# A mixture-of-experts layer on one core: the shared expert unscaled and gated at its output, tokens four to a partition, the last down product turned around

### What is the reference?

```python
g = jnp.einsum('bsd,edf->ebsf', h, Wg)
u = jnp.einsum('bsd,edf->ebsf', h, Wu)
expert_outs = jnp.einsum('ebsf,efd->ebsd', jax.nn.silu(g) * u, Wd)
expert_output = jnp.einsum('be,ebsd->bsd', gating_probs, expert_outs)
shared = jnp.einsum('bsf,fd->bsd', jax.nn.silu(h @ Sg) * (h @ Su), Sd)
sg = shared_gate_prob[:, :, None]
return (1.0 - sg) * expert_output + sg * shared      # and x is added to it
```

### What was edited?

- The shared expert's gate and up products both take plain x. Its output, in `y_ps`, is multiplied by the shared gate when it is complete (`scale_base`, DVE, into `base_t`, during expert 1); expert 1's down products then begin `y_ps` anew (they wait for `base_scaled`), and POOL adds `x_t` to `base_t` after its last preparation. DVE adds `base_t` to y at the end. `xs_nat`, its transposes and the splits of the shared expert's `xs` are gone, and the coefficient table has eight rows.
- Tokens lie four consecutive ones to a partition in x and in the output (2 KB pieces), so a 128-column block holds 32 tokens of each of four batches, and coefficients are applied through a four-dimensional view. x half 0 is issued from ACT's queue, Sg from SP's, in the order Sg, Su, x half 1, Sd.
- The first splits are shared out: x half 0 in two column halves (banks `y_ps[0]`, `h_ps[0]`), the shared weights' high parts between DVE and ACT, low parts between DVE and POOL. PE runs six zero matmuls, the transposes, two zero matmuls, then the first two units' gate and up products interleaved.
- Coefficients are computed by DVE after x_lo of half 1; POOL waits for them before it makes `x_t`.
- At the end y of half 0 is transposed inside the last unit, the last down product has `h_last` stationary, 128 tokens at a time, so it comes out token by token in `nat_ps`, and the transposes of y half 1 are added to the same banks. ACT and DVE copy one half each, and half 1 is stored by two DMAs, one from SP and one from ACT.
- The first routed expert and the last are written out, the loop has three passes over two experts.

```diff
-WARM_UP = 7
+WARM_UP = 6
+WARM_BETWEEN = 2
...
+        x_view = x.rearrange("b s d -> (b s) d").rearrange("(h p q) d -> h p q d", h=HALVES, q=NQ)
...
-            sp.dma_start(half(x_nat, 0), half(x_view, 0)).then_inc(x_loaded[0], DMA)
-            sp.dma_start(w_raw[0][:, UP, :, :], in_slices(Su)).then_inc(first_w_loaded[UP], DMA)
-            sp.dma_start(w_raw[0][:, DOWN, :, :], in_rows(Sd)).then_inc(first_w_loaded[DOWN], DMA)
-            sp.dma_start(half(x_nat, 1), half(x_view, 1)).then_inc(x_loaded[1], DMA)
+            sp.dma_start(w_raw[0][:, GATE, :, :], in_slices(Sg)).then_inc(first_w_loaded[GATE], DMA)
+            sp.dma_start(w_raw[0][:, UP, :, :], in_slices(Su)).then_inc(first_w_loaded[UP], DMA)
+            sp.dma_start(x_nat[:, 1, :, :], x_view[1]).then_inc(x_loaded[1], DMA)
+            sp.dma_start(w_raw[0][:, DOWN, :, :], in_rows(Sd)).then_inc(first_w_loaded[DOWN], DMA)
...
+                pool.tensor_tensor(tokens(xs[:, h, :]), tokens(x_t[:, h, :]), by_batch(c), ALU.mult)\
+                    .then_inc(xs_done, 1)
...
+            for h in range(HALVES):
+                pool.wait_ge(base_scaled, h + 1)
+                pool.tensor_tensor(base_t[:, h, :], base_t[:, h, :], x_t[:, h, :], ALU.add)\
+                    .then_inc(base_done, 1)
...
+            for i in range(2):
+                act.wait_ge(x_transposed, i + 1)
+                act.activation(x_hi[:, 0, i * HALF_N:(i + 1) * HALF_N], first_ps[i][:, 0:HALF_N], ACT.Copy)\
+                   .then_inc(x_hi_done, 1)
+            first_hi(GATE, 2, 4)
+            first_hi(UP, 0, 2)
...
+            def scale_base(h):
+                dve.wait_ge(down_done, NF * (h + 1))
+                c = sg_sb[:, h * HBATCH:(h + 1) * HBATCH]
+                dve.tensor_tensor(tokens(base_t[:, h, :]), tokens(y_ps[h][:, :]), by_batch(c), ALU.mult)\
+                   .then_inc(base_scaled, 1)
...
-                if k == UNITS - 2:
-
-                    dve.wait_ge(down_done, LAST + 1 - NF)
-                    dve.wait_ge(x_t_done, 1)
-                    dve.tensor_tensor(y_t[:, 0, :], y_ps[0][:, :], x_t[:, 0, :], ALU.add)\
-                       .then_inc(out_t_done, 1)
                 hidden(UNITS * E + k, k)
                 hidden_lo(UNITS * E + k - 1, (k - 1) % UNITS)
+                if k == UNITS - 2:
+                    dve.wait_ge(down_done, LAST + 1 - NF)
+                    dve.wait_ge(base_done, 1)
+                    dve.tensor_tensor(y_t[:, 0, :], y_ps[0][:, :], base_t[:, 0, :], ALU.add)\
+                       .then_inc(y0_ready, 1)
...
+                    if last and k == UNITS - 1:
+
+                        pe.wait_ge(y0_ready, 1)
+                        for q in range(NQ):
+                            turned = pe.transpose(g_ps[0][:, q * P:(q + 1) * P],
+                                                  y_t[:, 0, q * P:(q + 1) * P], ident[:, :])
+                        turned.then_inc(y0_transposed, 1)
...
-            pe.matmul(y_ps[1][:, :], w_raw[0][:, DOWN, NF - 1, :], h_last[:, :], start=False, stop=True,
-                      skip_group_check=True).then_inc(down_done, 1)
...
+            for q in range(NQ):
+                bank, at = nat_ps[q // HALF_Q], q % HALF_Q
+                pe.matmul(bank[:, at * D:(at + 1) * D], h_last[:, q * P:(q + 1) * P],
+                          w_raw[0][:, DOWN, NF - 1, :], start=at == 0, stop=False, skip_group_check=True)
```

More of the change, by code:

```diff
@@ new lines, in _ @@
+            dve.wait_ge(first_w_loaded[GATE], DMA)
+            first_hi(GATE, 0, 2)
+            dve.wait_ge(first_dve_hi, 1)
+            dve.tensor_tensor(w_lo[0][:, GATE, 0:2, :], w_raw[0][:, GATE, 0:2, :],
+                              f32(w_hi[0][:, GATE, 0:2, :]), ALU.subtract).then_inc(first_dve_lo, 1)
+            for i in range(2):
+                cols = slice(i * HALF_N, (i + 1) * HALF_N)
+                dve.wait_ge(x_hi_done, i + 1)
+                dve.tensor_tensor(x_lo[:, 0, cols], first_ps[i][:, 0:HALF_N], f32(x_hi[:, 0, cols]),
+                                  ALU.subtract).then_inc(x_lo_done, 1)
@@ new lines, in _ @@
+            dve.wait_ge(base_done, 2)
+            for i in range(2):
+                cols = slice(i * HALF_N, (i + 1) * HALF_N)
+                dve.tensor_tensor(y_t[:, 1, cols], y_ps[1][:, cols], base_t[:, 1, cols], ALU.add)\
+                   .then_inc(y1_ready, 1)
+            dve.wait_ge(nat_done, 2)
+            dve.tensor_copy(out_sb[:, 1, HALF_Q:NQ, :],
+                            nat_ps[1][:, 0:HALF_N].rearrange("p (q d) -> p q d", q=HALF_Q))\
+               .then_inc(nat_copied[1], 1)
@@ L462, in _, with warm @@
         @block.tensor
         def _(pe):
+            def warm(n):
+                for _ in range(n):
+                    pe.matmul(u_ps[1][:, :], zeros[:, 0:P], zeros[:, :], start=True, stop=True)
             pe.wait_ge(zeros_set, 1)
-            for _ in range(WARM_UP):
-                pe.matmul(g_ps[1][:, :], zeros[:, 0:P], zeros[:, :], start=True, stop=True)
+            warm(WARM_UP)
             pe.wait_ge(ident_built, 1)
-            def transpose(tokens, bank, first, done):
-                for b in range(HBATCH):
-                    last = pe.transpose(bank[:, b * S:(b + 1) * S], tokens[:, first + b, :],
-                                        ident[:, :])
-                last.then_inc(done, 1)
@@ new lines, in _ @@
+            warm(WARM_BETWEEN)
+            pe.wait_ge(first_dve_hi, 1)
+            for i in range(2):
+                cols = slice(i * HALF_N, (i + 1) * HALF_N)
+                pe.wait_ge(x_hi_done, i + 1)
+                for f in range(BANKS):
+                    pe.matmul(g_ps[f][:, cols], w_hi[0][:, GATE, f, :], x_hi[:, 0, cols], start=i == 0,
+                              stop=False, skip_group_check=True)
+            pe.wait_ge(first_dve_lo, 1)
+            for f in range(BANKS):
+                pe.matmul(g_ps[f][:, :], w_lo[0][:, GATE, f, :], x_hi[:, 0, :], start=False, stop=False,
+                          skip_group_check=True)
@@ L521, in _ @@
[L521 to L538 removed]
+                pe.wait_ge(hidden_done, k - BANKS + 1)
@@ new lines, in routed_expert @@
+                    begin = first and k >= LAG and (k - LAG) % NF == 0
+                    if begin:
+                        pe.wait_ge(base_scaled, (k - LAG) // NF + 1)
+                    down(base + k - LAG, (k - LAG) % UNITS, buf if k >= LAG else 1 - buf, begin=begin)
+            routed_expert(UNITS, 1, 0, 0, first=True)
+            with pe.Fori(0, MID) as i:
+                for q in range(2):
+                    routed_expert(2 * UNITS * i + UNITS * (q + 2), q,
+                                  2 * HALVES * i + HALVES * (q + 1), 2 * NF * i + NF * (q + 1))
```

352 lines of the change are left out of this document (166 added, 186 removed).

### What did one profiled run look like?

How to read it: one execution, slowest core, us unless ns; L and a number is a source line. 1 busy time by engine, 2 the same in 40 slices (tenths; PEclk the granted TensorE clock), 3 DMA queues, 4 the chain that set the end, 5 groups by cost and what they waited for, 6 DMA issues and landing times.

```text
span 161.7 us, 2332 instructions
## 1 busy us (share of the span) xinstructions
PE 155.3 (96%) x674; PEld 125.8 (78%) x674; DVE 99.0 (61%) x157; ACT 109.8 (68%) x203; POOL 76.3 (47%) x77
## 2 busy tenths in 40 slices
PE   7599999999999999999999999999999999999991
PEld 2378888888888888888888888888888888888860
DVE  0449766666666666666666566666666666666751
ACT  3368886686668766776687668766876687655541
POOL 4069878255725572557354735473547354400000
PEclk9999999999999999999999999999999999999998
DMA  5946006000600050006000600050000000000004
GB/s 116 249 163 192 3 0 195 4 0 4 195 0 0 6 191 4 0 0 192 3 0 0 192 2 0 0 183 11 0 0 0 0 0 0 0 0 0 0 0 130
DMA packets 9525, 8.22 MB, mean 51 GB/s; under 512 B 544, under 2 KB 7200, under 8 KB 9520
## 3 DMA queue, kind: packets, MB, share of 16 engines
q1 hardware_dynamic: 9312, 7.87, 15.5%
q10 hardware_dynamic: 144, 0.26, 0.9%
q0 software_dynamic: 64, 0.04, 0.8%
HBM read 7.64 MB, written 0.52 MB: 50 GB/s over the span
## 4 chain that ended last, share of the span: by engine, by line
PE 93%; DMA 3%; DVE 1%; issue 1%; DVEq 0%; POOLq 0%
PE y_ps L488 10%; PE y_ps L483 10%; PE y_ps L485 10%; PE u_ps L558 9%; PE g_ps L553 9%; PE g_ps L555 9%; PE g_ps L554 9%; PE u_ps L560 9%; PE u_ps L559 9%; DMA sg_sb<-in_condB_sharedgateprob 3%; PE g_ps L499 1%; PE g_ps L501 1%; PE g_ps L503 1%; PE u_ps L513 1%; PE u_ps L515 1%; PE u_ps L517 1%
## 5 line engine op out<-in xcount | busy, mean ns | idle before, releaser
L413 DVE TENSOR_TENSOR h_ps<-silu,u_ps 128x512 f32<-128x512 f32 x71 | 49.4, 696 | 50.8 <-PE u_ps L560 45.7
L314 ACT ACTIVATE h_hi<-h_ps 128x512 fp32r<-128x512 f32 x71 | 42.6, 600 | 39.7 <-DVE h_ps L413 39.7
L247 POOL TENSOR_TENSOR w_lo<-w_raw,w_hi 128x384 fp32r<-128x384 f32 x32 | 32.6, 1017 | 39.1 <-ACT w_hi L299 39.1
L419 DVE TENSOR_TENSOR h_lo<-h_ps,h_hi 128x512 fp32r<-128x512 f32 x71 | 48.6, 684 | 0.1
L306 ACT ACTIVATE silu<-g_ps 128x512 f32<-128x512 f32 x72 | 43.0, 597 | 0.3 <-PE g_ps L503 0.3
L252 POOL TENSOR_TENSOR xs_lo<-xs,xs_hi 128x512 fp32r<-128x512 f32 x16 | 20.7, 1291 | 16.3 <-ACT xs_hi L295 16.3
L488 PE MATMUL y_ps<-h_lo,w_hi 128*128 128x512 f32 x71 | 27.6, 389 | 0.0
L483 PE MATMUL y_ps<-h_hi,w_lo 128*128 128x512 f32 x71 | 27.6, 389 | 0.0
L485 PE MATMUL y_ps<-h_hi,w_hi 128*128 128x512 f32 x71 | 27.6, 389 | 0.0
L554 PE MATMUL g_ps<-x_lo,w_hi 128*128 128x512 f32 x64 | 24.9, 389 | 0.0
L558 PE MATMUL u_ps<-xs_hi,w_hi 128*128 128x512 f32 x64 | 24.9, 389 | 0.0
(11 more groups left out here) (61 smaller groups left out, 123.5 us busy)
## 6 DMA issues: line engine op xcount, KB each, us to landing
w_raw<-in_L_cond_Wg SPq DMA_DIRECT2D x8, 256.0 KB, 2.8
w_raw<-in_L_cond_Wu SPq DMA_DIRECT2D x8, 256.0 KB, 3.1
w_raw<-in_L_cond_Wd SPq DMA_DIRECT2D x8, 256.0 KB, 3.5
x_nat<-in_x SPq DMA_DIRECT2D x2, 256.0 KB, 6.0
out<-out_sb SPq DMA_DIRECT2D x2, 256.0 KB, 2.3
w_raw<-in_L_cond_Sg ACTq DMA_DIRECT2D x1, 256.0 KB, 3.6
w_raw<-in_L_cond_Su SPq DMA_DIRECT2D x1, 256.0 KB, 4.5
w_raw<-in_L_cond_Sd SPq DMA_DIRECT2D x1, 256.0 KB, 5.2
```

The lines of the kernel that those rows point to most:

```text
L314: act.activation(h_hi[k % HB][:, :], h_ps[k % BANKS][:, :], ACT.Copy)\
L413: dve.tensor_tensor((to or h_ps[k % BANKS])[:, :], silu[k % BANKS][:, :], u_ps[k % BANKS][:, :], ALU.mult).then_inc(hidden_done, 1)
L419: dve.tensor_tensor(h_lo[k % HB][:, :], h_ps[k % BANKS][:, :], f32(h_hi[k % HB][:, :]), ALU.subtract).then_inc(h_lo_done, 1)
```

### What were the times without the change?

| | us |
|---|---|
| median of three runs (163.27 to 164.56) | 163.94 |
| span of the profiled execution, first to last instruction | 161.7 |
| PE busy in it (674 matmuls recorded) | 155.3 |
| ACT busy | 109.8 |
| DVE busy | 99.0 |
| POOL busy | 76.3 |

### What happened to the run time?

New time over old: 0.9865, so faster.

The changed kernel takes 161.73 us, median of four runs (161.58 to 161.85). The kernel before took 163.61 in the runs beside it (162.66 to 164.56). The ratio is 0.9865, 95% interval 0.9831 to 0.9898: 1.35% faster. The forecast was 162.3, range 161.2 to 163.7. In the later batches the kernel before ran in two groups, 163.3 to 164.2 us (mean granted clock listed as 0.986 to 0.997) and 164.2 to 165.2 (listed as 1.0), and no run here shows why. The profiled execution spans 160.1 us where the one before spanned 161.7.

A forecast was written before the change was run, and what follows sets the result against it. PE was taken to bound the kernel, full in the middle, so time could move only at the ends: 163.94 - 1.9 (earlier start) + 0.7 (restart stall) - 0.45 (back) = 162.3 us, range 161.2 to 163.7.

The forecast's parts named there:

- The start of the gates: Front: x lands at 4.35, and the first gate matmul starts at 6.15 instead of 8.05, 1.9 us earlier.
- x lands no earlier: Rival, front: both first transfers share the engines, x lands at 5.05, 0.7 less gain, 163.0 us; chance 0.11.
- the forecast's case: Front and restart: the clock rises with the work, 1.9 us kept, and PE stalls once at the restart: 162.3; chance 0.42.
- the rival's 1.15: Rival, front: the clock rises at the same time as before, so 1.15 us is kept, not 1.9: 163.05; chance 0.25.
- If it rises after as many gate matmuls as before: Front: condition on the clock's rise under which the whole 1.9 us of the earlier start is kept.
- The stall at the restart: Front: PE waits for h_lo(1), 0.6 late, then 0.1 more at h_lo(3); together 0.7 us lost, range 0 to 1.2.
- The wait for y_t and the moved transposes: Back: PE waits about 0.25 for y half 0, then four transposes take 0.44; the last group starts 0.7 us later.
- The turned product: Back: the last down product as eight small passes takes 1.0 us, between 0.86 and 1.5; before, 0.86.
- about as long after: Back, sign of being right: the last store is issued about as long after the last unit as before.
- The store's own gain: Back: the last store has 128 KB instead of 256, saving 0.45 us; range -0.5 to 0.85.
- no restart stall: Rival, restart: DVE keeps up and PE does not stall there: 161.6 us; chance 0.15.
- The slower rival: Rival: POOL's L227, reading x four-dimensionally, takes longer than 1.04 us and stalls PE; about 166 us; chance 0.07.

The follow-up runs named there:

- a1: Changed kernel with the coefficients computed in DVE's idle stretch ahead of the cast of Sd: 161.82 us, ratio 0.9883 to before.
- a2: Changed kernel with the first two up units made one after the other instead of interleaved: 161.64 us, ratio 0.9861 to before.
- a3: Changed kernel without the two zero matmuls between the transposes and the gate matmuls: 161.93 us, ratio 0.9845 to before.
- d1: Changed kernel with Sd issued ahead of x half 1 on SP's queue: 161.75 us, ratio 0.9834 to before.
- b2: Changed kernel with the last down product not turned around, as in the kernel before: 162.31 us, ratio 0.9885 to before.
- c1: Changed kernel with eight start zeros, Sd before x half 1, Su's first slices split earlier, up by unit, coefficients on POOL, y half 0 after down: 159.93 us.
- c3: c1 with the shared gate and gates transfers issued from SP behind expert 0's weights instead of from POOL: 159.48 us, ratio 0.9701 to before.
- c2: c1 with x half 1 issued on ACT's queue behind x half 0: 159.50 us, ratio 0.9712 to before.
- g1: Kernel before with nine start zero matmuls instead of seven, and two more before the wait for the scaled x: 162.65 us, ratio 0.9901.
- b1: Changed kernel with y half 0 transposed behind the down unit of the last slot instead of ahead of it: 161.49 us, ratio 0.985 to before.

### Why was the prediction right, point by point?

**The bound and the two ends.** Right: PE 16.3 of 16.3 us in the middle, nothing moved there (E1 to the last up matmul 129.65 against 129.71).

**The start of the gates.** 6.15 predicted, 6.18 read, and the agreement is luck. x landed at 4.59 to 4.86 in six profiles (changed twice, a1, a2, a3, d1), not at 4.35: of the 0.7 that was expected, 0.4 came (4.67 beside 5.05). Whether 2 KB rows or ACT's queue gave it no run shows, since the change altered both. The rival "x lands no earlier" was half right. And the late x did cost; the starts only hide it:

```profile
5.68 1.06 PE L438 MATMUL u_ps<-zeros 128*128 128x512 bf16 x2
6.18 1.42 PE L472 MATMUL g_ps<-x_hi,w_hi 128*128 128x256 f32 x4
7.40 1.05 PE L476 MATMUL g_ps<-x_hi,w_lo 128*128 128x512 f32 x2
```

The gates are shown 0.50 behind two zero matmuls, and the next row 1.22 behind the gates, where the chain prices each at 0.85. In the chain the first gate matmul moved from 8.40 to 6.75: 1.65 us, not 1.9.

**The clock.** The term of the sum that was mis-sized is the front's: 1.9 taken, 1.36 measured, between the forecast's case and the rival's 1.15. About half of the missing 0.54 is the late start above; the rest is the clock. From the first gate matmul to the transposes of x half 1 the chain has 4.14 us (6.75 to 10.89), before 3.85 (8.40 to 12.25):

```profile
12.25 0.44 PE y_ps L473 x4
```

"If it rises after as many gate matmuls as before" was off by one or two: five and a half were slow before, seven are now, and the rival (same time of the program) wanted ten. So the rival's 1.15 is the nearer number, but the forecast's count is the nearer mechanism; the rise came 0.9 earlier in time than before. The statement of the Trainium skill ("TensorE: Matmul & The Clock Gate", Part 1) that the rise varies from run to run held: x1 at 10.26 to 10.76 in five profiles with this front and six zeros, and 8.45 and 8.74 in two. The step that was missing is the next bound. I priced an early clock at up to 2.3 and never asked what DVE would be waiting for then. It was Sd, fourth in its queue by the change, with a DVE cast ahead of hidden(0). The prediction checked the order of the queue only for x. This capped the gain of the early executions (E1 at 23.32 at best against 23.83: 0.5, not 2.3).

**The stall at the restart.** Both mechanisms were right, and a1 and a2 showed them: the late hidden(0), and ACT behind POOL behind the coefficients. The size was off: 0.7 predicted, 0.35 measured. coef was taken at 0.56 and took 0.29, the 8-column pass 0.16, so the DVE chain was 0.19 shorter than before, not 0.15 longer; the first wait was 0.31, not 0.6, the second 0.34, not 0.1. And a wait of a weight load is not a wait of the matmuls: 0.65 of waiting cost 0.36 of distance.

**The back.** The wait for y_t and the moved transposes, 0.7 predicted: 0.21 + 0.44. The turned product, 1.0 taken between 0.86 and 1.5: 0.89, so the loads hide like those of the transposes. Issue of the last store "about as long after": 4.24 from the last up matmul against 4.34. The store's own gain, 0.45: 2.81 to 2.38, 0.43. b2 showed what the term "beside these products" was worth, 0.8, which the prediction had used without pricing it.

**The sum.** -1.36 + 0.35 - 0.10 - 0.43 is -1.54, with 0.06 in the middle the 1.6 of the profiles. Predicted -1.65. It came out near because two errors of 0.5 and 0.35 had opposite signs; that part is luck. The medians say 1.88, and the ratio's interval is 1.7 to 2.8 us of 163.61, the profiles' 1.6 just below it; the kernel before spread over 1.9 us there.

The 162.3 itself lies 0.57 above the measured 161.73, and most of that is not in the terms. The sum was made against the profiled execution and 2.24 us were put on top, 163.94 less 161.7. But in every run that is listed with its span the time is 1.75 to 1.86 above it (161.85 with 160.1), so the execution that spans 161.7 took about 163.5 by an estimate from these, less than the 163.94. From there the same sum gives about 161.9, what the profiled run of the changed kernel took. By the time alone the rival "no restart stall", 161.6, would look like the right one; the two waits of 0.31 and 0.34 show that it is not. And 161.73 lies below 162.3, the prediction's own line for faster, to which it gave 0.43, and 0.50 to the same.

**The slower rival.** It did not come: POOL's L227 with 32 tokens to a coefficient takes 1.04 like L239:

```profile
L227 POOL TENSOR_TENSOR xs<-x_t,coef 128x512 f32<-128x512 f32 x16 | 16.4, 1041 | 0.2
```

### What carries over to other kernels?

When an early stretch gets faster, list what each engine does next in program order and when its input lands; a gain stops at the first transfer that was comfortable before. Parts of a front that bound one another in turn must be changed together: alone, none was clear of the noise here, together they gave 1.1% (c1), and 1.4% with the dip gone or gone around (c3, c2). And a matmul engine that waits for inputs can be given zero work until they land: that alone was worth 1.0% to the kernel before (g1).

### What did the runs show of the hardware?

- A DVE cast of 128x256 from SBUF took 0.28 to 0.29 us with POOL idle, and also when it began just ahead of POOL's pass (changed kernel: 6.69, POOL from 6.70). It took 0.84 when POOL's pass had begun 0.04 ahead of it (b1), 0.85 in b2. coef took 0.29 with POOL idle, 0.56 (before) and 1.04 (g1) when POOL had begun first. The Trainium skill ("GPSIMD Engine Reference", Specifications) says that POOL's SBUF interfaces are shared with VectorE, with contention when VectorE runs in a 2-port mode or reads two SBUF inputs. The rows agree in that VectorE's passes on SBUF took longer beside POOL's; which mode the cast ran in, and that the order of the starts decides, they do not show beyond these cases. The row of before from which I priced coef, 0.56, was one taken beside POOL. Timeline of b1, then of the changed kernel:

```profile
4.63 0.29 DVE L348 CAST w_hi<-w_raw 128x256 fp32r<-128x256 f32 x1 [3.48 <-DMA w_raw<-in_L_cond_Sg]
...
6.43 2.18 POOL L197 TENSOR_TENSOR w_lo<-w_raw,w_hi 128x256 fp32r<-128x256 f32 x3 [3.48 <-ACT w_hi L265]
6.47 0.84 DVE L348 CAST w_hi<-w_raw 128x256 fp32r<-128x256 f32 x1
```

```profile
6.69 0.28 DVE L348 CAST w_hi<-w_raw 128x256 fp32r<-128x256 f32 x1
6.70 2.23 POOL L197 TENSOR_TENSOR w_lo<-w_raw,w_hi 128x256 fp32r<-128x256 f32 x3 [3.76 <-ACT w_hi L265]
```

- With two small transfers issued early from POOL's queue all 16 DMA engines moved 113 to 262 GB/s for three microseconds (c1), and 345 to 381 with them issued late from SP's (c3).
- The granted clock read 1.00 in stretches in which 512 columns were 0.43 us apart, so at the start of these profiles the spacing of matmuls tells the level and the reading does not.
